# Softmax exponentials transposed by TensorE in PSUM instead of by DMA, in an eight-core attention and ternary FFN kernel

### What is the reference?

```python
def _L0_attn_ref(x, ...):                      # x: (16, 2048, 1024), 16 heads of 64
    qkv = x @ qkv_w + qkv_b
    q, k, v = jnp.split(qkv, 3, axis=-1)
    # local: each query sees the 128 keys up to and with itself
    allowed = (dist > 0) & (dist <= w) & (k_gpos[:, None, :] >= 0)
    attn = _softmax(where(allowed, q k^T / 8, NEG), axis=-1)
    local = attn @ v
    # latent: 64 mean-pooled tokens, 4 heads of 64, causal over chunks
    lattn = _softmax(where(lat_allowed, rq rk^T / 8, NEG), axis=-1)
    remote_h = (lattn @ rv) @ rout_w + rout_b
    gate = _sigmoid(local @ gl_w + remote_h @ gr_w)
    mixed = gate * local + (1.0 - gate) * remote_h
    return mixed @ out_w + out_b

def _L0_ffn_ref(x, w_gate, w_up, w_down):      # INNER 4096
    # _bitlinear: rows of x rounded to 127 steps of their maximum,
    # weights rounded to -1, 0, 1 times their mean absolute value
    gate = _silu(_bitlinear(x, w_gate))
    up = _bitlinear(x, w_up)
    return _bitlinear(gate * up, w_down)
```

### What was edited?

The four exponential blocks of a step are transposed by TensorE against an identity matrix. The results go, as bf16, into the halves of the score banks that are no longer read after VectorE has folded them. ScalarE copies them to PT, and GpSimd waits for that copy. Scores alternate between two pairs of banks (0 and 1, 2 and 3); the product with V has bank 4 alone (before, 2 and 3 in turn), and the fills go round over banks 5 to 7 (before, 4 to 7). The first product for V is done in two pairs of banks. The output weights `wo` are loaded in four pieces at steps 6, 8, 10 and 12 instead of in one at step 3. Phase 1 starts at step 6 with one chunk per step up to step 16 and then takes 12 chunks per unit (before: from step 4 two per step, then 10 per unit). The FFN rows of tile 0 are prepared from step 80 on, every 8 steps, those of tile 1 from step 113 on, every 6 steps (before: both from step 48 on, every 8 steps), and the DMA transposes of tile 1's rows stand later in the queue. In the hunks left out, buffers change their places in SBUF, the means use bank 4 instead of 3, a few waits follow their buffers, and the transposes stand among the fills in the other steps of a unit as in those shown.

```diff
@@ -32,11 +32,11 @@
 HO = (0, 2, 1, 3)
 NCH = 96
 NGU = 64
-P1_0 = 4
+P1_0 = 6
 P1_1 = 16
-MEAN_S = 77
-P2_0 = 79
-N_P2 = 48
+MEAN_S = 76
+P2_0 = 78
+N_P2 = 49
 RINGSEQ = [("gu", 0, s) for s in range(8)]
 for _i in range(1, NTILE):
@@ -83,7 +83,8 @@
             [],
             [],
             [("o", 0, -1), ("o", 1, -1)]]
-ROW_V = 6
+ROW_S0 = 80
+ROW_S1 = 113
 N_GE = 8
 EARLY = {0: (8,), 2: (9, 10), 3: (11,), 4: (12, 13, 14, 15), 5: (16,)}
 N_EARLY = 17
@@ -93,8 +94,10 @@
 def row_at(s, lag):
-    n, r = divmod(s - 8 * ROW_V - lag, 8)
-    return (divmod(n, QG),) if r == 0 and 0 <= n < 2 * QG else ()
+
+    short = {1: 0, 3: 2, 4: 2, 5: 3, 6: 3, 7: 3, 8: 5, 9: 6}[lag]
+    return ([(0, n) for n in range(QG) if s == ROW_S0 + 8 * n + lag] +
+            [(1, n) for n in range(QG) if s == ROW_S1 + 6 * n + short])
 def fill_order():
@@ -118,12 +121,12 @@
 def fill_bank(kind, part, u):
-    return 4 + FILL_AT[kind, part, u] % 4
+    return 5 + FILL_AT[kind, part, u] % 3
 def fill_before(kind, part, u):
-    n = FILL_AT[kind, part, u] - 4
+    n = FILL_AT[kind, part, u] - 3
     if n < 0:
         return None
     k, p, w = FILLS[n]
@@ -150,9 +153,9 @@
     if s < P1_1:
-        return 2 * max(s - P1_0, 0)
+        return max(s - P1_0, 0)
     v, j = divmod(s - P1_1, 8)
-    return min(2 * (P1_1 - P1_0) + 10 * v + (0, 1, 2, 3, 4, 4, 6, 8)[j], NCH)
+    return min(P1_1 - P1_0 + 12 * v + (0, 2, 3, 5, 6, 6, 8, 10)[j], NCH)
 def p1_chunks(s):
...
@@ -402,20 +405,7 @@
         e.wait_ge(sm["v_pool"], u - 1)
         e.dma_start_transpose(
             out=A("xhT")[:, (u % 2) * 2048:(u % 2 + 1) * 2048].rearrange("p (k t) -> p k t", k=8),
-            in_=xbf[u * 256:(u + 1) * 256, :]).then_inc(sm["x_tr"], 16)
-
-    def p_ready(e, s):
-
-        e.wait_ge(sm["p_tr%d" % (s % 2)], (s // 2 + 1) * 16)
-
-    def s_pT(e, s):
-
-        e.wait_ge(sm["a_exp"], s + 1)
-        if s >= 2:
-            e.wait_ge(sm["g_sel"], s - 1)
-        e.dma_start_transpose(
-            out=A("PT")[:, (s % 2) * 512:(s % 2 + 1) * 512].rearrange("p (n q) -> p n q", n=4),
-            in_=A("P")[:, (s % 3) * 512:(s % 3 + 1) * 512]).then_inc(sm["p_tr%d" % (s % 2)], 16)
+            in_=xbf[u * 256:(u + 1) * 256, :]).then_inc(sm["x_tr%d" % (u % 2)], 16)
     def s_lT(e, u, g):
@@ -490,8 +480,6 @@
         for v in range(0, NU + 2):
             for j in range(8):
                 s = 8 * v + j
-                if 0 <= s - 1 < NS:
-                    s_pT(e, s - 1)
                 if j == 3 and 0 <= v - 1 < NU:
                     s_lT(e, v - 1, 1)
                 if j == 7 and v < NU:
@@ -503,9 +491,6 @@
                 if s == 8 * (NU - 2) + 4:
                     for t in range(QG):
                         s_yT(e, 0, t)
-                if s == 8 * NU + 4:
-                    for t in range(QG):
-                        s_yT(e, 1, t)
                 if j == 2 and 2 <= v + 2 < NU:
                     s_xT(e, v + 2)
                 for k in p1_chunks(s - 1) if s < P2_0 else p2_chunks(s - 2):
@@ -593,6 +578,9 @@
         n = 7
         for i in range(NTILE):
             for m in range(8 if i else 5):
+                if i == 0 and m == 1:
+                    for t in range(QG):
+                        s_yT(e, 1, t)
                 if i == 1 and m in (3, 5, 6, 7):
                     s_yT(e, i + 1, (3, 5, 6, 7).index(m))
                 if i >= 2 and 2 <= m < 6:
@@ -635,7 +623,7 @@
         if u < 2:
             e.wait_ge(sm["a_x"], 2 * u + 2)
         else:
-            e.wait_ge(sm["x_tr"], (u - 1) * 16)
+            e.wait_ge(sm["x_tr%d" % (u % 2)], u // 2 * 16)
     def t_x(e, u, g):
         bk = t_bank(e, "x", g, u)
@@ -669,17 +657,18 @@
         mm.then_inc(sm["t_v"], 1)
     def t_v_first(e):
-        bk = [t_bank(e, "v", i, 0) for i in range(4)]
-        for piece in range(4):
-            e.wait_ge(sm["v_cast"], 10 + piece)
-            for i in range(4):
-                g, h = divmod(i, 2)
-                for k in (2 * piece, 2 * piece + 1):
-                    mm = e.matmul(pf(bk[i]), xh(0, k, g * 128, (g + 1) * 128),
-                                  A("wv")[:, k * 1024 + h * 512:k * 1024 + (h + 1) * 512],
-                                  start=(k == 0), stop=(k == 7))
-                if piece == 3:
-                    mm.then_inc(sm["t_v"], 1)
+        for pair in ((0, 1), (2, 3)):
+            bk = {i: t_bank(e, "v", i, 0) for i in pair}
+            for piece in range(4):
+                e.wait_ge(sm["v_cast"], 10 + piece)
+                for i in pair:
+                    g, h = divmod(i, 2)
+                    for k in (2 * piece, 2 * piece + 1):
+                        mm = e.matmul(pf(bk[i]), xh(0, k, g * 128, (g + 1) * 128),
+                                      A("wv")[:, k * 1024 + h * 512:k * 1024 + (h + 1) * 512],
+                                      start=(k == 0), stop=(k == 7))
+                    if piece == 3:
+                        mm.then_inc(sm["t_v"], 1)
     def t_rq(e, u):
         bk = t_bank(e, "rq", 0, u)
@@ -716,8 +705,9 @@
         cur, prev = (b % 4) * 128, ((b - 1) % 4) * 128
         e.wait_ge(sm["a_q"], q_count(u, qd))
         e.wait_ge(sm["a_k"], 4 * u + qd + 1)
-        if s >= 1:
-            e.wait_ge(sm["a_exp"], s)
+        if s >= 2:
+            e.wait_ge(sm["a_pt"], s - 1)
+        bk = 2 * (s % 2)
         for n in range(2):
             for hh in range(2):
                 och = 2 * qd + n
@@ -725,16 +715,27 @@
                             (u % 2) * 2048 + och * 256 + g * 128:(u % 2) * 2048 + och * 256 + (g + 1) * 128]
                 kr = A("kT")[hh * 64:hh * 64 + 64, och * 512:(och + 1) * 512]
                 if not first(u, g) and prev + 128 == cur:
-                    mm = e.matmul(pf(hh).rearrange("p (w n c) -> p w n c", w=2, n=2)[:, :, n], q,
+                    mm = e.matmul(pf(bk + hh).rearrange("p (w n c) -> p w n c", w=2, n=2)[:, :, n], q,
                                   kr[:, prev:prev + 256].rearrange("p (w c) -> p w c", w=2),
                                   start=True, stop=True)
                 else:
                     if not first(u, g):
-                        e.matmul(pf(hh, n * 128, n * 128 + 128), q, kr[:, prev:prev + 128],
+                        e.matmul(pf(bk + hh, n * 128, n * 128 + 128), q, kr[:, prev:prev + 128],
                                  start=True, stop=True)
-                    mm = e.matmul(pf(hh, 256 + n * 128, 384 + n * 128), q, kr[:, cur:cur + 128],
+                    mm = e.matmul(pf(bk + hh, 256 + n * 128, 384 + n * 128), q, kr[:, cur:cur + 128],
                                   start=True, stop=True)
         mm.then_inc(sm["t_sc"], 1)
+
+    def t_trans(e, s):
+
+        if not 0 <= s < NS:
+            return
+        e.wait_ge(sm["a_exp"], s + 1)
+        for n in range(4):
+            o = (s % 3) * 512 + n * 128
+            mm = e.transpose(pb(2 * (s % 2) + n // 2, 512 + n % 2 * 128, 640 + n % 2 * 128),
+                             A("P")[:, o:o + 128], A("ident"))
+        mm.then_inc(sm["t_tr"], 1)
     def t_pv(e, s):
         u, j = divmod(s, 8)
@@ -742,8 +743,8 @@
         b = 2 * u + g
         e.wait_ge(sm["g_sel"], s + 1)
         e.wait_ge(sm["v_v"], 4 * u + 2 * g + 2)
-        if s >= 2:
-            e.wait_ge(sm["v_nrm"], s - 1)
+        if s >= 1:
+            e.wait_ge(sm["v_nrm"], s)
         for n in range(4):
             head = 4 * qd + HO[n]
             for half in range(2):
@@ -751,7 +752,7 @@
                     continue
                 slot = (b - 1 + half) % 4
                 o = (s % 2) * 1024 + half * 512 + n * 128
-                mm = e.matmul(pf(2 + s % 2, n * 65, (n + 1) * 65), A("PTm")[:, o:o + 128],
+                mm = e.matmul(pf(4, n * 65, (n + 1) * 65), A("PTm")[:, o:o + 128],
                               A("vT")[:, slot * 1040 + head * 65:slot * 1040 + (head + 1) * 65],
                               start=(half == 0 or first(u, g)), stop=(half == 1))
         mm.then_inc(sm["t_pv"], 1)
...
@@ -875,6 +877,7 @@
                     if last and v != NU:
                         t_o(e, v - 2, 2)
                         t_o(e, v - 2, 3)
+                    t_trans(e, s - 1)
                     if old:
                         t_at(e, v - 1)
                 if j == 1:
@@ -885,12 +888,15 @@
                         t_o(e, v - 2, 3)
                     if new:
                         t_qk(e, "q", v + 1, 0)
+                    t_trans(e, s - 1)
+                    if new:
                         t_qk(e, "q", v + 1, 1)
                         t_qk(e, "q", v + 1, 2)
                 if j == 2:
                     if old:
                         for i in range(4):
                             t_r(e, v - 1, i)
+                    t_trans(e, s - 1)
                     if now:
                         t_rkv(e, v)
                     if new:
...
@@ -906,21 +913,28 @@
                     if old:
                         for i in range(4):
```

(80 more changed lines are left out.)

### What does the profiler show before the change?

The page is one execution under the profiler, slowest core; times in us unless marked ns, Lnnn a source line. Parts: engine busy times, 40 slices in busy tenths (PEclk is TensorE's granted clock), DMA queues, the critical chain, the costliest instruction groups (busy, mean ns, idle before and its releaser), DMA issues.

```text
span 2224.8 us, 39917 instructions; the slowest of 8 cores (2211.2 to 2224.8 us)
## 1 busy us (share of the span) xinstructions
PE 2055.0 (92%) x12226; PEld 1067.8 (48%) x12226; DVE 1617.1 (73%) x2785; ACT 695.8 (31%) x1432; POOL 449.7 (20%) x574
## 2 busy tenths in 40 slices
PE   6489999888887888999999999999999999999998
PEld 5256665555554643443444444444444444444443
DVE  3578888888787867668858758758758758718765
ACT  3276666654555654244101101101101101101100
POOL 0033343334555645123000000000000000000001
PEclk9689999999999999999999999999999999999999
DMA  9999998995999997597535335335335333322323
GB/s 288 184 243 243 230 230 221 234 246 144 235 236 234 252 258 204 178 292 210 185 104 156 128 114 157 128 114 156 128 114 151 134 114 109 138 76 95 133 76 114
DMA packets 255534, 388.63 MB, mean 175 GB/s; under 512 B 177152, under 2 KB 189824, under 8 KB 240768
## 3 DMA queue, kind: packets, MB, share of 16 engines
q1 hardware_dynamic: 226080, 313.05, 51.5%
q10 hardware_dynamic: 28224, 62.99, 8.6%
q0 software_dynamic: 1024, 10.03, 2.8%
HBM read 290.13 MB, written 72.35 MB: 163 GB/s over the span
## 4 chain that ended last, share of the span: by engine, by line
PE 68%; DMA 10%; DVEq 6%; DVE 5%; SPq 5%; issue 4%; ACT 1%; POOL 0%; ACTq 0%; POOLq 0%
PE ps L980 33%; PE ps L1025 17%; PE ps L657 5%; DMA PT<-P 3%; PE ps L828 3%; PE ps L666 3%; DMA localT<-localQ 3%; SPq L403 2%; DMA slab<-tff 1%; PE ps L1052 1%; PE ps L1043 1%; SPq L416 1%; DVEq L1160 1%; DVEq L1127 1%; DVE pm L1534 1%
## 5 line engine op out<-in xcount | busy, mean ns | idle before, releaser
L980 PE MATMUL ps<-xqT,ring 128*128 128x512 bf16 x3968 | 865.5, 380 | 17.2 <-DVE inner L1492 11.9
L980 PEld LDWEIGHTS ps<-xqT,ring 128*128 128x128 fp8e4 x3968 | 388.4, 98 | 491.6 <-issue 30.5
L1856 ACT ACTIVATE sg<-ps,mcols 128x512 f32<-128x512 f32 x248 | 170.5, 687 | 1014.3 <-PE ps L980 937.5
L1025 PE MATMUL ps<-ring,q 128*128 128x512 fp8e4 x1792 | 390.2, 379 | 0.0
L1492 DVE TENSOR_TENSOR inner<-sg,ps 128x512 f32<-128x512 f32 x248 | 169.5, 683 | 161.1 <-PE ps L980 147.8
L1025 PEld LDWEIGHTS ps<-ring,q 128*128 128x128 bf16 x1792 | 175.3, 98 | 208.3
L1534 DVE TENSOR_REDUCE pm<-inner 128x512 f32<-128x2048 f32 (+2 forms) x57 | 205.5, 3604 | 2.5 <-DVE inner L1492 2.2
L1669 ACT ACTIVATE P<-ps,nmax 128x128 bf16<-128x128 f32 x512 | 146.4, 371 | 189.2 <-DVE nmax L1115 168.0
L1448 DVE TENSOR_TENSOR qt<-inner,sxbc 128x512 f32<-128x512 f32 x256 | 176.6, 690 | 4.5 <-issue 0.5
L1464 DVE TENSOR_SCALAR q<-qt 128x512 bf16<-128x512 f32 x256 | 108.4, 424 | 89.2 <-PE ps L1025 89.0
L1971 POOL TENSOR_TENSOR ors<-omv,cols 128x1 f32<-128x1 f32 x32 | 11.8, 370 | 776.5 <-DVE omv L1597 776.5
(11 more groups left out here) (163 smaller groups left out, 2244.0 us busy)
## 6 DMA issues: line engine op xcount, KB each, us to landing
ring<-tape SPq DMA_DIRECT2D x96, 1024.0 KB, 5.5
slab<-tff SPq DMA_DIRECT2D x160, 512.0 KB, 6.8
res<-xin SPq DMA_DIRECT2D x32, 512.0 KB, 6.1
y1d<-res SPq DMA_DIRECT2D x32, 512.0 KB, 7.2
dslab<-tff ACTq DMA_DIRECT2D x32, 512.0 KB, 10.3
yb<-y1nd SPq DMA_DIRECT2D x32, 512.0 KB, 8.9
yout<-yb ACTq DMA_DIRECT2D x32, 512.0 KB, 2.9
ys<-y1d SPq DMA_DIRECT2D x24, 512.0 KB, 9.9
```

The lines of the kernel that those rows point to most:

```text
L980: mm = e.matmul(pf(bs + og % 4), seg[:, ((og % 8) * 8 + k) * 128:((og % 8) * 8 + k + 1) * 128], xqT(i)[:, k * 512:(k + 1) * 512], start=(k ...
L1025: mm = e.matmul(pf(bk + t), A("q2")[:, kk * 512 + t * 128:kk * 512 + (t + 1) * 128], seg[:, (kk % 16) * 512:(kk % 16 + 1) * 512], start=(k ...
L1856: e.activation(A("sg")[:, (c % 2) * 512:(c % 2 + 1) * 512], pf(bank_s(i) + (2 * c) % 4), AF.Silu, scale=A("mcols")[:, 0:1]).then_inc(sm["a ...
```

### How long did it take before?

| what | value |
|---|---|
| time, median of 3 (lowest to highest) | 2230.0 us (2228.63 to 2233.47) |
| the profiled execution | 2226.37 us, span 2224.8 us |
| TensorE busy | 2055.0 us (92%) |
| VectorE busy | 1617.1 us (73%) |
| ScalarE busy | 695.8 us (31%) |
| GpSimd busy | 449.7 us (20%) |
| DMA moved | 388.63 MB, 175 GB/s; 177152 of 255534 packets under 512 B |

### What was predicted before the run?

The prediction took TensorE as the fullest attention engine (171.7 of 200 us busy), the rest being waits. Gains of 40 + 25 + 10 less costs of 30 and 3 gave net 42 us: 2186 us, between 2150 and 2216.

### Faster or slower?

The edit cost 0.85% of the run time.

The changed kernel took 2253.99 us (median of 5 runs) against 2231.89 us of the kernel before; the ratio is 1.0085, 95% interval 1.0054 to 1.0116: about 19 us slower. One of the five executions was in the chip's slower state (2454.91 us); the ratio leaves it out, the median counts it, which is why the medians stand 22 us apart. The forecast was 2186 us.

The account below looks back on a forecast made before the run.

Parts of the forecast that it names:

- The two DMA transposes at the start: Start of the attention: DMA transposes of the exponentials, 16.44 and 31.42 us on the chain, become a few us each; about 40 us gained.
- Half of 50 us of other waits: After the start: TensorE's waits for masked exponentials (15.5), score buffer (16.8) and transposed local result (17.7) halve, some 25 us gained.
- 10 us of clock: Attention stage: a fuller TensorE sees its clock, 0.95 in the stretch, near 1 more often; about 10 us gained.
- 512 transposes were to cost 30 us: TensorE in the attention: 128-column transposes at half to all of 0.109 us each, 28 to 56 us, taken as 30.
- Three us for the banks: Fewer fill banks and a single bank for the product with V cost 3 us, mainly in the first fills.
- The strongest way to the slower side: Start's 40 us exchanged for other queue waits, transposes cost 56 us: about 2254 us; chance of slower 0.07.

### Why the prediction of a faster kernel was wrong

The forecast was 2186 us, 42 us less (42 off 2230.0 is 2188, a slip of 2 us that changes nothing); the kernel takes about 19 us more, ratio 1.0085 (1.0054 to 1.0116). The main cause of the outcome is the move of the FFN's rows to the end of the attention, which the sum left out: with only the rows put back at their old steps the kernel took 1.0029 times the time of before (1.0010 to 1.0048), so that about 12.5 of the 19 us are theirs (4 to 21 with both intervals). In the traces the last chunk of FFN tile 1 came 19.8 us sooner for it (1117.0 to 1097.2 us, medians over the cores).

Without the move of the rows the change would still not have been faster, since its gains fell short and its costs ate them: unit 0 became 13.2 us shorter where 40 were forecast, and TensorE's idle time between units 1 and 13 fell by 10 us where 25 were. Against that, the 512 transposes load the engine that is already the fullest: made twice, they added another 0.94%, about 21 us by the times (10 to 31 with both intervals) and 9.2 us by the traces. The new division of the banks, put alone into the kernel before, cost 6.5 us (ratio 1.0029, 1.0009 to 1.0050). These parts come from different runs and places and do not close to the 61 us between forecast and result.

Step by step:

- *The two DMA transposes at the start, 47.9 us on the chain of waits, were to give about 40 us.* This is the term that was mis-sized most, by 27 us. The two waits did go, but unit 0 went from 61.9 to 48.7 us, 13.2 us, and part of that needs the slower pace of the weight chunks: with the old pace put back unit 0 took 51.0 us and unit 1 66.6 instead of 50.2. Two reasons can be read. The next units took 44 to 47 us each, so no more than 15 to 18 us stood above the pace of the rest; and TensorE was not idle under the two transposes: on core 1 it was busy 31.8 of the 60 us from 60 to 120 before, and 46.0 after. The time of a wait on the chain is not what its removal gives; the other work of the same stretch comes next.
- *Half of 50 us of other waits, and 10 us of clock, were to go.* The waits for the masked exponentials went and that for the score buffer shrank from 16.8 to 6.7 us, but the waits of the fills (projections and gates) grew: for VectorE to read the remote projection (`hr`) out of its bank from 19.2 to 27.0 us, for ScalarE to write the latent attention weights (`lattnT`) from 1.3 to 10.1 us. ScalarE now makes the copies too; what they cost was not taken alone. Between units 1 and 13 TensorE's idle time fell by 10 us in all (75.3 to 65.0 us, medians over the cores). The clock came near its forecast of 10 us: the time lost to a granted clock under 1 (one less the clock, times the length) fell from 22.8 to 10.6 us in the same units.
- *512 transposes were to cost 30 us, from half the rate of 256-column matmuls.* Making them twice added 21 us by the times, 0.041 us each, 9.2 us by the traces, 0.018 each, and 0.055 each in units 1 to 5, where TensorE is nearly full. By the middle of either reading this step was on the safe side. Their row in the profile, 217 to 219 ns each, is no price; they overlap. The Trainium skill, page "Perfetto Trace Analysis", section "Tensor Engine Instruction (MATMUL, LD_WEIGHTS)", says that TensorE's end time is computed by the profiler and not observed; the doubled run agrees, in that a transpose more cost 18 to 55 ns where the row says 219.
- *Three us for the banks.* They cost 6.5 us (2 to 11). With three fill banks TensorE waits more for VectorE to empty one: the wait for `hr` was 29.8 us with the banks changed alone, 19.2 before.
- *The moved rows were not in the sum at all.* This omission made two thirds of the loss, though the sign would have been wrong without it too (1.0029). In the changed kernel they cost 17.0 us between unit 14 and chunk 31 of the FFN (234.3 us against 217.3 with the rows put back) and gave back 5.3 us in units 6 to 13. Up to chunk 22, 11.8 us of the loss come with VectorE's work on the rows: in the 180 us from unit 14 on it was busy 138.5 us on core 1, against 123.0 with the rows put back. From there to chunk 63 the rows cost another 9.4 us in the median and up to 18 on single cores. The last row is quantized only after the attention, so the DMA transposes of tile 1's rows are issued between 941 and 970 us on core 1, when the chunks of the down weights are read, rounded and stored. There stores land late, ScalarE waits 22.4 us for them (none of this wait with the rows put back), and the gate's activations come late. That it is the transposes which slow the stores was not shown by a run of its own.
- *The strongest way to the slower side was put at 2254 us*, which is what came, but from another sum: there the start's gain was lost and the transposes cost 56 us. In truth the start's gain came in part, the transposes cost 9 to 21 us and the banks 6.5, and the rows, which were not in it, 12.5. That the time agrees is luck.

Why the late rows hurt here and not alone: put into the kernel before, they changed nothing (ratio 1.0004, 0.9983 to 1.0024). They cost 11.4 us from unit 14 to chunk 31 there too, but shortened units 6 to 13 by 23 us (415.0 to 392.0). In the changed kernel the same move shortens them by 5.3 us only. A likely reason is the queue. With P transposed by DMA, each step needs SyncE's queue, and a row's load, store and waits stand in that queue; with the transposes on TensorE the steps no longer pass through it, and SyncE's part of the chain is down from 5% to 1%. Then both edits take away the same wait, and its removal can be gained once. No run took the queue alone, and there is a rival: the second score buffer. In units 6 to 13 the late rows take some 20 us of work off VectorE in either kernel (345 to 324 us busy, and 342 to 325), and in the kernel before TensorE's wait for exponentials in the single score buffer fell with it, from 16.7 to 7.4 us; in the changed kernel, with two buffers, the wait for a score buffer was 6.3 us with the rows early and 5.4 with them late. Which of the two it is stays open.

Two things stay open. Whether the late place of tile 1's transposes costs anything once the rows are early: the kernel so built had a ratio of 1.0058 (1.0037 to 1.0080) against 1.0029 (1.0010 to 1.0048), with traces that agree within 0.6 us at the start of unit 14 and at chunks 31 and 63. And why units 1 to 5 are 16.4 us longer: the transposes explain about 8.8 us and the banks 4.5, the remaining 3 us were not isolated. The denser phase 1 is not the cause, since units 2 to 5 took 191.6 us with it and 191.8 at the old pace. A candidate are TensorE's waits for ScalarE, which now makes the copies to PT: in units 2 to 5 those for `lattnT` rose from 0.6 to 3.0 us (0.9 with the banks changed alone), and 2.7 us for PT are new; whether they are the 3 us was not tested.

### What carries over to other kernels?

Before moving work to the engine that is already the fullest, charge it in full and credit the removed wait only with what stands above the pace of the neighbouring units: here 47.9 us on the chain were worth 13.2. Every reordering in a diff needs a line of its own in the sum, with what else runs at the new place; here the rows, which looked like bookkeeping, made two thirds of the loss. And a reordering that costs nothing alone (ratio 1.0004) can cost when it comes with another change: its gain may be one that the other has already taken.

### What did the runs show of the hardware?

The eight DMA transposes of rows from DRAM took between 1.2 and 8.5 us each to issue in SyncE's queue in the changed kernel; four of them in a row stood ahead of the ring loads from 941 to 970 us. And in three kernels TensorE lost less to its clock the less it idled: in units 6 to 13 it was idle 60.1 us in the kernel before, 45.6 in the changed one and 40.0 with the transposes made twice, and the time lost to a granted clock under 1 was 19.6, 7.7 and 4.3 us. So 3.4 us of what the doubled transposes took came back by the clock.
